# Zero fills, routing steps and late fetches moved in a fused attention and expert kernel

**Profiler page.** How to read it: one execution, slowest core, us unless ns; L and a number is a source line. 1 busy time by engine, 2 the same in 40 slices (tenths; PEclk the granted TensorE clock), 3 DMA queues, 4 the chain that set the end, 5 groups by cost and what they waited for, 6 DMA issues and landing times.

```text
span 819.4 us, 11826 instructions
## 1 busy us (share of the span) xinstructions
PE 675.2 (82%) x3524; PEld 524.3 (64%) x3524; DVE 528.4 (64%) x1048; ACT 356.0 (43%) x953; POOL 195.3 (24%) x200
## 2 busy tenths in 40 slices
PE   4898789776999999693999998999787994899930
PEld 3666677665877877572778777787565663566620
DVE  2888989976786778762788987888673333000333
ACT  4454345333454555350455644354233552455520
POOL 0000061050005000400108404630502054002443
PEclk9999999989999999896999999999897999799985
DMA  8674352337356444536547744663454489666896
GB/s 257 186 212 133 106 198 70 113 132 213 123 155 233 155 163 149 196 109 201 144 144 243 235 156 164 232 193 117 154 154 137 143 280 319 231 204 218 289 324 194
DMA packets 103389, 151.15 MB, mean 184 GB/s; under 512 B 9440, under 2 KB 49888, under 8 KB 103328
## 3 DMA queue, kind: packets, MB, share of 16 engines
q1 hardware_dynamic: 93088, 116.83, 44.7%
q0 software_dynamic: 10240, 33.56, 12.1%
HBM read 90.77 MB, written 59.59 MB: 184 GB/s over the span
## 4 chain that ended last, share of the span: by engine, by line
PE 58%; DVE 15%; DMA 11%; issue 6%; SPq 4%; ACT 2%; POOL 2%; POOLq 0%; DVEq 0%; ACTq 0%
PE y L655 28%; PE h_ps L724 8%; PE o_ps L739 7%; DMA got<-outputs,out_of 6%; PE xg_ps L713 4%; PE t_ps L631 3%; PE m_ps L681 3%; SPq L324 3%; DVE weighted L854 2%; DVE weighted L851 2%; DMA sorted_rows<-zeros 2%; DVE x L988 2%; PE t_ps L641 2%; DVE qs L820 2%; PE t_ps L668 1%
## 5 line engine op out<-in xcount | busy, mean ns | idle before, releaser
L655 PE MATMUL y<-pair,toep 128*128 128x320 f32 (+1 forms) x1280 | 341.4, 416 | 16.7 <-DVE weighted L840 15.3
L655 PEld LDWEIGHTS y<-pair,toep 128*128 128x128 f32 x1280 | 240.1, 195 | 78.1 <-issue 22.8
L724 PEld LDWEIGHTS h_ps<-wa,xg_turned 128*128 128x128 f32 x736 | 96.0, 198 | 61.2 <-issue 61.1
L988 DVE SCALAR_TENSOR_TENSOR x<-got,share,x 128x512 f32<-128x512 f32 x64 | 48.0, 751 | 118.9 <-DMA got<-outputs,out_of 117.8
L724 PE MATMUL h_ps<-wa,xg_turned 128*128 x736 | 104.7, 287 | 6.0 <-ACT hidden_turned L561 5.7
L840 DVE TENSOR_TENSOR weighted<-y,qs 128x320 f32<-128x320 f32 x128 | 62.5, 488 | 72.7 <-PE y L655 71.4
L415 POOL TENSOR_TENSOR rstd<-ve,minus_half 128x2 f32<-128x2 f32 (+3 forms) x25 | 20.0, 800 | 370.4 <-DVE ve L800 370.4
L453 POOL DMA_INDIRECT got<-outputs,out_of x64 | 75.9, 1185 | 117.4 <-DMA outputs<-yo 63.2
L739 PE MATMUL o_ps<-wb,hidden_turned 128*128 x184 | 101.4, 634 | 0.9 <-ACT yo L567 0.9
L713 PE MATMUL xg_ps<-cst,xg 128*128 128x128 f32 x368 | 59.8, 288 | 48.5 <-DMA xg<-sorted_rows 38.5
L440 POOL DMA_INDIRECT sorted_rows<-xn,slot_of x64 | 80.4, 1256 | 36.5 <-DVE slot_of L919 19.4
(11 more groups left out here) (100 smaller groups left out, 722.1 us busy)
## 6 DMA issues: line engine op xcount, KB each, us to landing
xg<-sorted_rows SPq DMA_DIRECT2D x92, 256.0 KB, 3.9
outputs<-yo SPq DMA_DIRECT2D x92, 256.0 KB, 3.1
c_in<-in_c_t_dram SPq DMA_DIRECT2D x32, 352.0 KB, 4.8
sorted_rows<-zeros SPq DMA_DIRECT2D x39, 256.0 KB
x<-in_x_t_dram SPq DMA_DIRECT2D x32, 256.0 KB, 5.0
c_row<-in_c_flat_dram SPq DMA_DIRECT2D x32, 256.0 KB, 3.7
toep<-padded_taps SPq DMA_DIRECT2D x32, 256.0 KB, 4.2
weighted<-in_x_turned_dram SPq DMA_DIRECT2D x32, 256.0 KB, 3.3
```

Of the source, the lines that this page charges most:

```text
L655: product = pe.matmul(y_ps[no % YB][:, 0:hi - lo], toep[:, h % 2, (r - n) * P:(r - n + 1) * P], pair[:, h % 2, n, lo:hi], start=(n == 0), ...
L724: product = pe.matmul(h_ps[:, 0:RANK], xgt[:, n * P:(n + 1) * P], wa_flat[:, bass.ds(offsets[t] + n * RANK, RANK)], start=(n == 0), stop=( ...
L988: added = nc.vector.scalar_tensor_tensor(x[:, h, :], got[:, h % GR, k, :], share[:, k, h:h + 1], x[:, h, :], ALU.mult, ALU.add)
```

**Old kernel.**

| | before |
|---|---|
| median of 3 runs | 827.38 us (824.91 to 830.96) |
| the profiled execution: time, span | 821.24 us, 819.4 us |
| TensorE matmul (PE) busy | 675.2 us (82%) |
| TensorE weight load (PEld) busy | 524.3 us (64%) |
| VectorE (DVE) busy | 528.4 us (64%) |
| ScalarE (ACT) busy | 356.0 us (43%) |
| GpSimd (POOL) busy | 195.3 us (24%) |
| granted TensorE clock, mean | 0.933 of full |
| PE's share of the chain that ended last | 58% |
| DMA's share of it | 11% |
| moved by DMA | 151.15 MB, mean 184 GB/s |

**Reference program.**

```python
def _L0_xattn_ref(k, v, q, ssm_kernel, D, head_dim):      # k = v = ctx, q = layernorm(x)
    kv = jnp.einsum('bhil,bhjl->bijhl', k_, v_)           # 2 batches, 32 heads of 8, L = 512
    y = irfft(rfft(kv, n=2 * L) * rfft(ssm_kernel, n=2 * L))[..., :L]
    out = y + kv * D[None, None, None, :, None]
    out = jnp.einsum('bijhl,bhil->bjhl', out, q_)
...
def _L0_ffn_ref(hidden_states, router_w, Wa, Wb):         # 4096 rows of 512, 8 experts, rank 128
    norm = jnp.maximum(jnp.linalg.norm(x, axis=-1, keepdims=True), 1e-12)
    routing_weights = jax.nn.softmax(x / norm @ router_w, axis=-1)
    rw, selected_experts = jax.lax.top_k(routing_weights, 2)
    rw = rw / jnp.sum(rw, axis=-1, keepdims=True)
    for e in range(N_EXPERTS):
        out = out + combine[:, e, None] * (x @ Wa[e] @ Wb[e])
...
x = x + _L0_xattn_ref(ctx_2048, ctx_2048, _layernorm(x, axis=-1), L0_xattn_ssm_kernel, L0_xattn_D, 8)
x = x + _L0_ffn_ref(_layernorm(x, axis=-1), L0_ffn_router_w, L0_ffn_Wa, L0_ffn_Wb)
```

**Modification.** The zero fills of a window go out two at a time in the first four positions of the slot before the window opens, where they had gone out together at its end. The rest of `open_window` stays at the end of that slot. Routing is cut into `first_choice` and `second_choice`, and the table into `keep_ends` (a copy that frees the PSUM columns), `make_table` and `find_outputs`; they stand between the weighings of units 5, 6 and 7. On TensorE q of the next head is turned ahead of x2, x2 is turned after unit 4, and units 5 to 7 follow one position earlier each; ScalarE's order follows. After slot 32 up to four heads are fetched a slot instead of two, into eight more buffers that lie in the memory of `pair` and `qs`. Stores of finished heads are issued a slot later, and the loads of the expert weights three slots later.

```diff
-TAB, YTAB = 12, 17
+CHOSEN = 5
+TAB, YTAB = 13, 18
+MORE = 8
...
-        while j < H and len(some) < (1 if s < H else 2) and done_slot(window_of_head(j)) < s:
+        while j < H and len(some) < (1 if s <= H else 4) and done_slot(window_of_head(j)) < s:
...
+def buffer_of(h):
+    return h % GR if h < EARLY else GR + (h - EARLY) % MORE
...
+        spare = [a[:].rearrange("p i n c -> p (i n c)")[:, k * 2 * L:(k + 1) * 2 * L] for a in (pair, qs) for k in range(MORE // 2)]
+        fetched_to = [(got[:, i] if i < GR else spare[i - GR]).rearrange("p (k n) -> p k n", k=2) for i in range(GR + MORE)]
...
+            def clear_rows(win, e):
+                if e == 0:
+                    sp.wait_ge(s_tab, YTAB * win + TAB)
+                    ends[win] = loaded(mybir.EngineType.SP, table[0:1, win % 2, 0:E], ROWS - P)
+                sp.dma_start(sorted_x[bass.ds(ends[win][e], P), :].rearrange("p (n c) -> p n c", n=NB), no_row).then_inc(s_zero, 16)
+
             def open_window(win):
-                sp.wait_ge(s_tab, YTAB * win + TAB)
-                ends = loaded(mybir.EngineType.SP, table[0:1, win % 2, 0:E], ROWS - P)
-                for e in range(E):
-                    sp.dma_start(sorted_x[bass.ds(ends[e], P), :].rearrange("p (n c) -> p n c", n=NB), no_row).then_inc(s_zero, 16)
...
             def weights(s):
-                if s < NB:
+                n = s - 3
+                if 0 <= n < NB:
...
+                    for win in range(NW):
+                        if s == opens(win) - 1 and p < E // 2:
+                            clear_rows(win, 2 * p)
+                            clear_rows(win, 2 * p + 1)
...
-                for h in fetched(s - 1):
+                for h in fetched(s - 2):
                     store(h)
...
-                if h >= GR:
-                    pool.wait_ge(s_fin, h - GR + 1)
+                i = buffer_of(h)
+                if h == EARLY:
+                    pool.wait_ge(s_wt, NU * H)
+                if uses_of(h) > 1:
+                    pool.wait_ge(s_fin, max(j for j in range(h) if buffer_of(j) == i) + 1)
...
# ScalarE
+                if s + 1 < H:
+                    q_out(s + 1)
+                evacuate(s, 2)
+                if s < H:
+                    copy_tails(s, 0)
                 if 1 <= s <= H:
                     keep_x2(s - 1)
-                if s < H:
-                    copy_tails(s, 0)
-                evacuate(s, 2)
-                if s + 1 < H:
-                    q_out(s + 1)
-                if 1 <= s <= H:
                     square_x2(s - 1)
...
# TensorE: turn_c
-                if h:
+                if h >= 3:
+                    pe.wait_ge(s_x2, h - 2)
+                elif h:
                     pe.wait_ge(s_qev, 2 * h)
# turn_x2
                 if h + 2 < H:
-                    pe.wait_ge(s_d0, h + 3)
+                    pe.wait_ge(s_qev, 2 * (h + 3))
# logits, at a window's first head
-                        pe.wait_ge(s_tab, YTAB * window_of_head(h))
+                        pe.wait_ge(s_tab, YTAB * (window_of_head(h) - 1) + 1)
# the slot
+                if following:
+                    turn_q(s + 1)
+                experts(s, 2)
+                if this:
+                    convolve(s, 4)
                 if back:
                     turn_x2(s - 1)
                     logits(s - 1)
-                experts(s, 2)
-                if following:
-                    turn_q(s + 1)
                 experts(s, 3)
                 if this:
-                    convolve(s, 4)
+                    convolve(s, 5)
                 experts(s, 4)
                 if this:
-                    convolve(s, 5)
+                    convolve(s, 6)
                 experts(s, 5)
                 if this:
-                    convolve(s, 6)
                     convolve(s, 7)
...
# VectorE, the slot
                 if routed:
                     slots(quad)
-                    if QUAD * quad + QUAD - 1 == last_head(window_of_head(QUAD * quad)):
-                        make_table(window_of_head(QUAD * quad))
+                if ended is not None:
+                    keep_ends(ended)
...
-                if s % QUAD == 0 and 0 <= (s - 4) // QUAD < NQ:
-                    route((s - 4) // QUAD)
                 if this:
                     weigh(s, 5)
+                if choosing:
+                    first_choice((s - 4) // QUAD)
+                if ended is not None:
+                    make_table(ended)
                 if s % QUAD == 2 and 0 <= (s - 6) // QUAD < NQ:
                     shares((s - 6) // QUAD)
+                if this:
+                    weigh(s, 6)
+                if choosing:
+                    second_choice((s - 4) // QUAD)
+                if ended is not None:
+                    find_outputs(ended)
                 if s <= H:
                     for h in fetched(s - 1):
                         combine(h)
                 if this:
-                    weigh(s, 6)
                     weigh(s, 7)
```

More of the change, by code:

```diff
@@ L147, with uses_of @@
 GATHER = gathers()
-END = max(SLOTS, len(GATHER)) + 1
+END = max(SLOTS, len(GATHER)) + 2
+EARLY = sum(len(some) for some in GATHER[:H + 1])
+def buffer_of(h):
+    return h % GR if h < EARLY else GR + (h - EARLY) % MORE
+def uses_of(h):
+    return len([j for j in range(h + 1) if buffer_of(j) == buffer_of(h)])
 def fetched(s):
@@ L222, in build @@
         full = sb("full", [P, E * max(E, max(WINDOWS))])
-        of_e = sb("of_e", [P, 4, E])
+        of_e, ends_sb = sb("of_e", [P, 4, E]), sb("ends_sb", [P, E])
         upto = full[:, 0:E * E]
@@ L233, in build @@
         yo = sb("yo", [P, TR, L])
-        got = sb("got", [P, GR, 2, L])
+        got = sb("got", [P, GR, 2 * L])
+        spare = [a[:].rearrange("p i n c -> p (i n c)")[:, k * 2 * L:(k + 1) * 2 * L] for a in (pair, qs) for k in range(MORE // 2)]
+        fetched_to = [(got[:, i] if i < GR else spare[i - GR]).rearrange("p (k n) -> p k n", k=2) for i in range(GR + MORE)]
         y_ps = [bank(f"y{i}") for i in range(YB)]
@@ L267, in build @@
         s_yo = [sem(f"outputs_stored{i}") for i in range(TR)]
-        s_g = [sem(f"outputs_fetched{i}") for i in range(GR)]
+        s_g = [sem(f"outputs_fetched{i}") for i in range(GR + MORE)]
         s_got, s_part, s_fin, s_out = sem("slot_parts"), sem("first_share_added"), sem("head_finished"), sem("stored")
@@ L292, in _ @@
         def _(sp):
-            rows = {}
+            rows, ends = {}, {}
             no_row = zeros[:].unsqueeze(1).to_broadcast([P, NB, P])
@@ L370, in weights @@
             def weights(s):
-                if s < NB:
-                    sp.dma_start(wa[:, :, s, :], w_a[:, s * P:(s + 1) * P, :].rearrange("e p n -> p e n")).then_inc(s_wa, 16)
-                    part = slice(2 * s, 2 * s + 2)
+                n = s - 3
+                if 0 <= n < NB:
+                    sp.dma_start(wa[:, :, n, :], w_a[:, n * P:(n + 1) * P, :].rearrange("e p n -> p e n")).then_inc(s_wa, 16)
+                    part = slice(2 * n, 2 * n + 2)
                     sp.dma_start(wb[:, part], w_b[part].rearrange("e p n -> p e n")).then_inc(s_wb, 16)
@@ L449, in fetch @@
                         pool.wait_ge(s_yo[i], 16 * uses)
-                if h >= GR:
-                    pool.wait_ge(s_fin, h - GR + 1)
+                i = buffer_of(h)
[3 more added lines that the diff above has]
+                    pool.wait_ge(s_fin, max(j for j in range(h) if buffer_of(j) == i) + 1)
                 for k in range(2):
-                    nc.gpsimd.indirect_dma_start(got[:, h % GR, k, :], None, outputs_of[win],
-                                                 bass.IndirectOffsetOnAxis(out_of[:, k, h:h + 1], 0)).then_inc(s_g[h % GR], 16)
+                    nc.gpsimd.indirect_dma_start(fetched_to[i][:, k, :], None, outputs_of[win],
+                                                 bass.IndirectOffsetOnAxis(out_of[:, k, h:h + 1], 0)).then_inc(s_g[i], 16)
             nc.gpsimd.memset(minus_half[:], -0.5).then_inc(s_set, 1)
@@ L637, in turn_q @@
                 pe.wait_ge(s_d0, h + 1)
-                if h >= 2:
-                    pe.wait_ge(s_x2, h - 1)
                 for n in range(NB):
@@ L661, in turn_x2 @@
                 if h + 2 < H:
-                    pe.wait_ge(s_d0, h + 3)
+                    pe.wait_ge(s_qev, 2 * (h + 3))
                 else:
-                    pe.wait_ge(s_qev, 2 * H)
-                    if h == H - 1:
-                        pe.wait_ge(s_x2, h)
+                    pe.wait_ge(s_x2, h)
                 for n in range(NB):
@@ L869, in lengths, with wide, masks_of, first_choice @@
                 nc.vector.tensor_scalar(nn2[:, lo:hi], nn2[:, lo:hi], 1e-24, None, ALU.max).then_inc(s_nn, 1)
-            def route(q):
+            def wide(a):
+                return a.unsqueeze(2).to_broadcast([P, QUAD, E])
+            lower = preference.unsqueeze(1).to_broadcast([P, QUAD, E])
+            def masks_of(q):
```

(46 more changed lines are left out.)

**Predicted.** From about 200 to 600 us TensorE is mostly 92 to 97% busy, so its own waits are the loss. Terms 29 + 9 + 3 + 6 = 47 us off 827.4 give 780, with contention 783 us; range 766 to 803 us.

**After the run.** Change in run time: -9.5%.

| | before | after |
|---|---|---|
| median of the kernel | 826.14 us (822.92 to 830.96) | 747.5 us (746.23 to 753.25) |
| ratio, 95% interval | | 0.9048 [0.8987, 0.9109] |
| span of the profiled execution | 819.4 us | 751.5 us |
| TensorE busy | 675.2 us (82%) | 661.3 us (88%) |
| TensorE idle up to its last product | 112.4 us | 66.6 us |

The kernel is 78.6 us faster, and the two profiled spans lie 67.9 us apart. The difference of the spans divides without a rest: 45.8 us less idle time of TensorE, 13.9 us less busy time for the same 3524 instructions, and 8.2 us less tail (last product at 787.55 us before, 727.89 us after).

A forecast was written before the change was run, and what follows sets the result against it.

The forecast's parts named there:

- The turn of q ahead of x2: On TensorE, x2's turn waits 9.2 us for the next head's product; with q ahead, about 3 us of that goes.
- Zero fills: At window openings, fills issued a slot earlier take some 9 us from each; 29 us off 38.5 us of row waits.
- The table's small steps: Seventeen VectorE steps hold the logits 15.6 us; set between late weighings they partly return as PSUM bank waits; 9 us off.
- The tail: Sixteen late heads fetched through two buffers; ten break the round trip, 64 us at 318 GB/s against 70; 6 us off.
- The feared way to the slower side: Small steps fill three banks, eight times 3 us; later x2 holds the shared bank, 1 us in 32 slots; about 840 us.

**Why the prediction was right or wrong.**

The forecast was 783 us, 766 to 803 us; the kernel takes 747.5 us. The direction was right, the size was not: 47 us were summed and 78.6 us came.

**The main cause.** TensorE bounds the kernel, and it had been waiting in many places, with a lowered clock behind the longer waits. In the profiled executions, 67.9 us apart, TensorE's idle time before its last product fell from 112.4 to 66.6 us, its busy time for the same instructions fell from 675.2 to 661.3 us, and the tail behind it from 31.8 to 23.6 us. Undoing one part of the change at a time cost 22.9 us (zero fills back in the opening), 15.2 us (VectorE's small steps back in one piece), 11.1 us (late fetches through two buffers) and 24 us (the old order of TensorE's and ScalarE's steps, with x2 turned ahead of q). These add to 73 us of the 81.3 us between the kernel before and the changed kernel in the same set (827.88 and 746.58 us). The parts act on each other, so the sum is no exact division of the gain.

**The turn of q ahead of x2, taken for 3 us, is the step that failed: undoing it cost 24 us.** The prediction priced one wait, 9.2 us in which the turn of x2, the attention's result, stood for the product of the next head, and took a third of it off. That wait did not fall at all; it went from 9.2 to 13.2 us, now ahead of the turn of q. The gain lay in other rows. With the old order put back alone, TensorE's wait for ScalarE's turned hidden rows grows from 3.2 to 9.4 us and its logits wait 4.8 us more; less 1.7 us of smaller differences, these are the 9.3 us of idle time that come back. Its busy time grows by 10.2 us, and it works 38.7 us at the lower clock against 23.6 us; at half pace there, an estimate, that is 7.5 of the 10.2 us. The share is rough, for the changed kernel itself was busy at the lower clock for 23.6 us in one execution and 31.5 us in another. VectorE had waited 31.2 us for the evacuated q, about 1 us in each slot, waits 5.7 us after, and 26.2 us again with the old order; that this wait is what holds TensorE is not shown. The 24 us are of the whole order, the places of the late units and ScalarE's order with it, and part of them comes from the old order meeting VectorE's new one: in the kernel before, the hidden rows cost 5.7 us and not 9.4 us.

**The clock was left out of the sum.** The prediction counted a wait at its length. In the kernel before, a wait of the logits of 5.04 us for the table of tiles is followed by 4.5 us at a granted clock of 0.50, in which TensorE is busy for 4.26 us and gets through 18 instructions; kept busy with products that nobody reads, it got through 30 in the same time, at 1.00. That kernel, otherwise the kernel before, took 816.9 against 826.4 us although 8.8 us of its added products stood where nothing was waited for. The lower level is 1.2 GHz, the upper 2.4 GHz. The Trainium skill, in "TensorE: Matmul & The Clock Gate", section "What's actually happening", says that an idle TensorE falls to half rate; this case's rows agree, with 0.50 after the wait and 1.00 without it. Under the change TensorE was busy 31.5 us at the lower level instead of 54.0 us, which at half pace, an estimate, is 11 of the 13.9 us by which its busy time fell.

**Zero fills, 29 us forecast.** The waits for gathered rows fell by 18.4 us, from 38.5 to 20.1 us, not by 29, and 22.9 us of time came back when this was undone, with 18.8 us of waits. The mechanism was right for the first three openings, but not the 9 us from each: the first opening had cost 4.86 us in all and still costs 4.18 us, for TensorE had other work until 197.55 us while the fills went out from 189.31 us on; the second fell from 12.58 to 3.44 us and the third from 7.91 to 2.16 us. It was wrong for the last. That opening was said to cost most, 12.6 us, but the 12.58 us belonged to the second, at 384.56 us; the last had 11.54 us and a wait of 1.60 us before it. There the sync queue, moved a slot earlier, reads the ends of the regions (4.45 us) and issues the fills while the window before is still gathered, and one of its gathers took 7.88 us to land at 378 GB/s of transfers. TensorE still waits 10.3 us in three pieces (4.40, 4.68 and 1.24 us); with the fills undone it waits 9.22 us.

**The table's small steps, 9 us forecast.** 15.2 us came back when they were undone: 10.2 us of waits for the table, 2.2 us for weighed units and 9.3 us of busy time, less 6.6 us of gains elsewhere. The prediction feared that the steps would return as waits for PSUM banks. They did not: the waits for weighed units were 16.2 us before and 9.3 us after, and with the steps undone they rise by 2.2 us. There was room: VectorE's own waits for units were 96.5 us before and are 71.4 us after. The wait of 15.6 us for the table vanished whole, because the logits now wait only for a copy that frees the PSUM columns, and not for the table.

**The tail, 6 us forecast.** 11.1 us came back when it was undone. The forecast took 318 GB/s for what the transfers can do and found 64 us for the stretch from the third window's first fetch to the end; it took 61.9 us, against 69.9 us before. That the 64 us came so near is in part luck, for the rate was no limit: the kernel after moves 378 GB/s over 20 us, and 354 GB/s while TensorE is busy for 17.8 us of 20. The Trainium skill, in "DMA: Bandwidth & Descriptors", section "Specifications", gives about 358 GB/s as one core's share of HBM, the 716 GB/s of a stack halved; the 378 GB/s measured here, on one core, with reads and writes together, lie above it.

**Left out.** The weights' loads, three slots later, had no term. In the kernel before, VectorE waited 3.9 us for the load of the turned x, which took 4.41 us from 57.82 us on, and TensorE 3.87 us behind it. From the turn of the fourth head's c, the rows of the context, to the next it took 19.0 us; it takes 14.8 us in the kernel after and 14.9 to 15.1 us in the other runs that load the weights late. Over four slots, from the second head's c to the sixth's, the kernel before took 62.3 us and the changed kernel with the old order, where the weights still load late, 59.9 us. So 2 to 4 us is what the traces suggest; that part alone was not run, nor were the stores that go out a slot later.

**The feared way to the slower side** did not come: neither did the banks fill nor did the later turn of x2 hold the shared bank (a wait of 0.3 us for x2's turn is all that is listed). Its 840 us did not follow from its terms either: 8 times 3 us and 32 times 1 us are 56 us more, and with the other 18 us of gain kept and none for the zero fills that is about 865 us.

**What to carry to other kernels.**

On an engine that bounds the kernel, price a wait at its length and then at what the clock takes after it: read the granted clock behind each long wait, and the same instruction's time at both levels. When an issue moves to an earlier place in a queue, look at what else stands in that queue there. When the order of two operations on a shared bank changes, list who waits for each of them on every engine, not only the wait in front of the operation that is moved. A transfer rate seen in a chain of waits through two buffers is what that chain asks for, and no measure of what the queues can give.

**What the runs showed of the hardware that was not expected.**

- Busy time of the same 3524 TensorE instructions moved between 654.8 and 675.2 us over seven profiled executions, lowest where two buffers hold the late fetches and highest in the kernel before. It is no constant of the work. TensorE was busy at the lower clock for 14.4 us in the one and 54.0 us in the other.
- Work that nobody needs, 39.0 us of it on the engine that bounds the kernel, made the kernel before 9.5 us faster.
- Over 20 us the queues moved 378 GB/s at a share of 1.02, while the third window's tiles, late fetches and stores of heads ran together; one gather took 7.88 us to land, and TensorE waited for gathers for 4.40, 4.68 and 1.24 us.
